# Weights loaded in later steps, head 1 turned before head 0's convolution, and products of zeros on TensorE around the first turns

### Which function is being tuned?

```python
kv = vr[:, :, :, None, :] * x2r[:, :, None, :, :]
y = jnp.fft.irfft(jnp.fft.rfft(kv, n=fft_size) * k_f[None, :, None, None, :], n=fft_size)[..., :L]
y = y + kv * skip
out = jnp.einsum('bhijl,bhil->bhjl', y, x1r)
...
probs = jax.nn.softmax(SOFTCAP * jnp.tanh(x @ w_gate / SOFTCAP), axis=-1)
_, idx = jax.lax.top_k(probs, TOPK)
...
for e in range(E):
    h = jax.nn.silu(x @ w1[e]) * (x @ w3[e])
    out = out + h @ w2[e] * weights[:, e:e + 1]
```

### What does the change do?

The first loads of weights no longer stand four at once in step 0: they go out one by one from step 2 and three in two steps from step 6, the last in step 13 instead of 12. The seven filler stores, which stood ahead of step 0, go out one in each of the steps 3 to 9. The load of the bias stands ahead of the load of head 0's Toeplitz matrix. On TensorE ten products of zeros stand ahead of head 0's turn and six behind it, and the bias and head 1's turn stand ahead of head 0's first convolution; head 0's skip rows stand between its two convolutions. VectorE takes the moments of head 2 ahead of head 0's products, and GpSimd takes the factors of heads 2 and 3 apart. ScalarE copies head 1's turned rows behind the skip matrix.

```diff
@@ sync
             pad_k(1)
-            load_toep(0)
             sp.dma_start(bias_rows[:, :, :], bass.AP(tensor=fside.tensor, offset=0,
                                                      ap=[[NH, H], [0, B], [1, NH]])).then_inc(s_bias, 16)
+            load_toep(0)
...
-            sp.wait_ge(s_filler, 1)
-            for n in range(SPARE):
+
+            def weights_by(t):
+
+                return max(0, t - 1 if t <= 5 else min(4 + (t - 5) * 3 // 2, 2 * E))
+
+            def spare_rows(n):
+                after(sp, s_filler, 1)
                 sp.dma_start(regions[E * CAP + n * P:E * CAP + (n + 1) * P, :], filler[:, :]).then_inc(s_fillw, 16)
...
-                for n in ((0, 1, 2, 3) if t == 0 else (t + 3,)):
-                    if n < 2 * E:
-                        load_weights(n)
+                for n in range(weights_by(t - 1), weights_by(t)):
+                    load_weights(n)
+                if 3 <= t < 3 + SPARE:
+                    spare_rows(t - 3)
@@ gpsimd
             skip_in(0)
-            rstd_of(2, 2)
+            rstd_of(2, 1)
             for t in range(H):
                 if t + 1 < H:
                     products(t + 1, 0)
+                if t == 0:
+                    rstd_of(3, 1)
@@ scalar
             normalise(1)
-            take_vc(1)
             act.wait_ge(s_bias_ps, 1)
...
             skip_matrix(0)
+            take_vc(1)
             normalise(2)
@@ vector
             first_stats(1)
+            first_stats(2)
             first_products(0)
             first_products(1)
-            first_stats(2)
             first_stats(3)
@@ tensor
-            pe.wait_ge(s_consts, 2)
...
+            def zeros(n):
+
+                for _ in range(n):
+                    pe.matmul(conv_ps[1][:, 0:P], kzero[:, :], kzero[:, :], start=True, stop=True)
+
+            pe.wait_ge(s_kzero, 1)
+            zeros(10)
+            pe.wait_ge(s_consts, 2)
             transpose_vc(0)
-            conv(0, 0)
+            zeros(6)
             pe.wait_ge(s_bias, 16)
             pe.transpose(mix_ps[:, 0:H], bias_rows[:, :, :].rearrange("h b i -> h (b i)"),
                          ident[0:H, 0:H]).then_inc(s_bias_ps, 1)
             transpose_vc(1)
+            conv(0, 0)
+            pe.wait_ge(s_bias_pp, 1)
+            skip_rows(0)
             conv(0, 1)
             transpose_vc(2)
-            pe.wait_ge(s_bias_pp, 1)
-            skip_rows(0)
```

### What does the profiler show before the change?

One profiled execution on the slowest core, in us unless ns is written; L12 is line 12 of the kernel. 1 busy time (PEld: TensorE's weight loads), 2 busy tenths in 40 slices (PEclk: granted clock), 3 DMA queues, 4 the chain that ended last, 5 costly groups with the idle time before them and its releaser, 6 DMA issues.

```text
span 354.9 us, 6351 instructions
## 1 busy us (share of the span) xinstructions
PE 324.2 (91%) x1463; PEld 230.6 (65%) x1464; DVE 215.2 (61%) x521; ACT 142.8 (40%) x384; POOL 174.8 (49%) x152
## 2 busy tenths in 40 slices
PE   1899799999999999977999999999999999999980
PEld 0344355555554545555888888888888888888860
DVE  4689799999999996784877343343234324423420
ACT  2363767667554235377372223222322322232220
POOL 5368678899999925752231333233223323332331
PEclk9999999999999999999999999999999999999996
DMA  5799957788872313643323323332242323223000
GB/s 152 219 262 350 353 180 222 246 236 220 244 229 71 103 63 97 201 93 59 59 32 59 63 39 50 56 58 32 52 61 38 51 49 59 34 46 59 3 2 0
DMA packets 37896, 39.99 MB, mean 113 GB/s; under 512 B 5360, under 2 KB 32752, under 8 KB 37872
## 3 DMA queue, kind: packets, MB, share of 16 engines
q1 hardware_dynamic: 29712, 30.36, 29.8%
q0 software_dynamic: 7152, 8.43, 14.1%
q10 hardware_dynamic: 1008, 0.92, 0.9%
HBM read 26.14 MB, written 16.56 MB: 120 GB/s over the span
## 4 chain that ended last, share of the span: by engine, by line
PE 59%; DVE 17%; issue 12%; DMA 5%; POOL 2%; ACT 1%; SPq 1%; POOLq 1%; DVEq 0%; ACTq 0%
PE conv_ps L1222 27%; PE rank_ps L1269 8%; PE gate_ps L1269 8%; DVE z L795 8%; PE conv_ps L1101 5%; PE mix_ps L1258 4%; DMA xr<-in_x_dram 2%; PE vc_ps L1149 2%; DVE mixT L801 2%; POOL regions L490 2%; DVE mix_ps L823 1%; DVE xn L811 1%; PE conv_ps L1200 1%; DMA regions<-rows,dest 1%; DMA xin<-regions 1%
## 5 line engine op out<-in xcount | busy, mean ns | idle before, releaser
L524 POOL DMA_INDIRECT out_dram<-ys,idx x39 | 61.5, 1576 | 135.9 <-ACT ys L716 76.0
L1101 PE MATMUL conv_ps<-kv,toep 128*128 128x512 f32 x192 | 89.0, 607 | 2.2 <-DVE kv L943 2.2
L1016 DVE COPY gT<-mix_ps 128x512 f32<-128x512 f32 x35 | 24.2, 692 | 92.4 <-PE mix_ps L1258 92.4
L1222 PE MATMUL conv_ps<-W13h,xTh 128*128 (+1 forms) x140 | 64.2, 458 | 1.5 <-DVE xTl L1001 1.5
L473 POOL TENSOR_TENSOR kv<-vcT 128x1024 f32<-128x1024 f32 x30 | 58.2, 1952 | 6.3 <-PE conv_ps L1101 4.7
L1101 PEld LDWEIGHTS conv_ps<-kv,toep 128*128 128x128 f32 x192 | 35.2, 193 | 37.7 <-issue 35.0
L1222 PE MATMUL conv_ps<-W13h,xTl 128*128 (+1 forms) x140 | 55.2, 394 | 0.0
L1222 PE MATMUL conv_ps<-W13l,xTh 128*128 (+1 forms) x140 | 55.0, 393 | 0.0
L795 DVE TENSOR_TENSOR z<-conv_ps,vcT 128x1024 f32<-128x1024 f32 x32 | 38.9, 1217 | 3.6 <-PE conv_ps L1101 3.5
L801 DVE TENSOR_REDUCE mixT<-z 128x128 f32<-128x1024 f32 x32 | 39.0, 1220 | 1.1
L490 POOL DMA_INDIRECT regions<-rows,dest x32 | 31.7, 990 | 8.3 <-issue 7.4
(11 more groups left out here) (174 smaller groups left out, 445.0 us busy)
## 6 DMA issues: line engine op xcount, KB each, us to landing
W<-in_L_ffn_w_dram SPq DMA_DIRECT2D x24, 512.0 KB
xin<-regions SPq DMA_DIRECT2D x39, 129.0 KB, 2.5
kpad<-in_L_xattn_k_dram SPq DMA_DIRECT2D x16, 128.0 KB, 3.8
toep<-kpad SPq DMA_DIRECT2D x16, 128.0 KB, 3.4
out_dram<-xn SPq DMA_DIRECT2D x16, 128.0 KB, 2.9
xr<-in_x_dram SPq DMA_DIRECT2D x14, 128.0 KB, 4.5
cr<-in_ctx_dram SPq DMA_DIRECT2D x14, 128.0 KB, 4.4
regions<-filler SPq DMA_DIRECT2D x12, 129.0 KB, 2.8
```

The source lines that it names most:

```text
L524: pool.indirect_dma_start(out=out_rows, out_offset=bass.IndirectOffsetOnAxis(ap=idx[q4][:, :], axis=0), in_=ys[q][:, :], in_offset=None, b ...
L1016: dve.tensor_copy(gT[:, q].rearrange("p m t -> p (m t)"), g).then_inc(s_gT, 1)
L1101: mm = pe.matmul(conv_ps[m][:, c * 512:(c + 1) * 512], toep[:, h % 3, (m - n) * P:(m - n + 1) * P], kv[:, h % 2, n].rearrange("p b j i -> ...
L1222: mm = pe.matmul(bank, x_part[:, r, m, :], w_part, start=(m == 0 and w_part is high and x_part is xTh), stop=(m == LB - 1 and x_part is xTl))
```

### How fast was the old version?

| | before |
|---|---|
| median of three runs | 357.0 us |
| profiled execution, its own time | 356.7 us |
| its span in the profile | 354.9 us |
| TensorE products, busy | 324.2 us (91%) |
| VectorE busy | 215.2 us (61%) |
| GpSimd busy | 174.8 us (49%) |
| ScalarE busy | 142.8 us (40%) |
| moved by DMA | 39.99 MB, mean 113 GB/s |

### Did it help?

The edit saved 1.5% of the run time.

| | before | after |
|---|---|---|
| median of six runs | 356.85 us (356.22 to 359.14) | 352.43 us (351.29 to 352.89) |
| ratio of the runs, 95% interval | | 0.985 (0.9821 to 0.988) |
| profiled execution, its own time | 356.7 us | 352.85 us |
| its span in the profile | 354.9 us | 351.1 us |
| TensorE / VectorE / GpSimd busy | 324.2 / 215.2 / 174.8 us | 329.7 / 216.3 / 176.8 us |

The change makes the kernel faster: the medians differ by 4.4 us, and the ratio times 357.0 us gives 351.6 us. The forecast was 353.8 us.

What follows compares the result with a forecast made beforehand. The prediction took nearly full VectorE and TensorE as the bound where the heads are mixed. It summed 1.8 us for the start and 1.4 us for the hole to 3.2 us, 357.0 to 353.8 us, range 352.0 to 356.4 (8 in 10).

Steps and rivals of the forecast that it cites:

- the limit: Where the kernel mixes 16 heads, VectorE and TensorE are nearly full, so an earlier head 0 or closed hole arrives nearly whole.
- The start: First term, at head 0's convolution: faster products and head 1's turn moved into the wait before it, counted as 1.8 us.
- The part for the faster clock: At head 0's convolution: TensorE, kept working beforehand, runs it mostly at full speed, about 1.8 us saved.
- the hole near 40 us: Second term: TensorE's 2.0 us wait for ScalarE's rows shrinks as weights and filler rows no longer crowd there, 1.4 us counted.
- the DMA engines near 1.0 of their time: In later steps: 3 MB of weights and 0.9 MB of filler bring queues from 0.83 and 0.84 near 1.0.
- the forecast's picture of the worst case: Later steps: two holes of 2.0 us, first experts delayed some 2 us, time about 358.5 us; chance of slower 0.09.
- the last weights would not hold the first experts: In the later steps: the last weights go out a step later, still ahead of the first expert's products.

### Why was the prediction right in its direction and wrong in its size?

The forecast was 353.8 us, 352.0 to 356.4, a gain of 3.2 us. The medians give a gain of 4.4 us, at the low edge of that range, and the ratio of 0.985 gives 351.6 us, below it. In what follows the lead is how much earlier than in the kernel before VectorE begins to multiply a head by its context, in one trace of each kernel.

- The main cause of the gain is that weights and filler rows left the first steps of the DMA queue. With the loads moved alone the kernel took 353.43 us, ratio 0.9894 (0.9841 to 0.9947); with the new start alone it took 357.61 us, ratio 1.0017 (0.9992 to 1.0041), which is no gain. Both together took 352.43 us; the intervals of that ratio (0.9821 to 0.988) and of the loads alone overlap, so the 1.0 us between them is not clear of the noise.
- The forecast took VectorE and TensorE, busy from 27 us on, for the limit, so that what head 0 begins earlier and a hole that closes would reach the end nearly whole. This step failed. Near 30 us the limit was the queue: with the new start alone the heads were 3.08 us ahead at head 2, and the rows of x were still used no earlier, at 34.44 us where the kernel before used them at 33.10; behind them the heads were 0.91 us late. With the loads moved too, the lead passed that place and grew to 5.90 us, but only 3.62 us of it reached the last head. Without the products of zeros the lead at head 2 was 1.41 us less and the time the same, 352.59 us.
- The start was to bring 1.8 us. This term was mis-sized: it brought 3.1 us of lead at head 2. The part for the faster clock was near: without the products of zeros the lead there is 1.41 us less. That figure is rough, as two traces with the same start and no zeros, the kernel before and the one with the loads moved alone, lie 1.01 us apart at head 2. The earlier skip rows of head 0 bring 0.4 us: with them put back behind its second convolution the lead there is 2.66 us. The rest, 1.25 us, is left for the new order of the turns and of what hangs on them; no run took it apart.
- Of the hole near 40 us, 1.4 of 2.0 us were counted. This term was mis-sized too, it was 2.8 us: the lead rose from 3.08 us at head 2 to 5.90 at head 6, and by 2.83 us with the loads moved alone. One wait of TensorE was taken for the whole, while VectorE idled 2.5 of the 9 us from 36 to 45 in the kernel before, and ScalarE had waited 8.2 us for x.
- That the moved loads would bring the DMA engines near 1.0 of their time from 60 to 100 us was right (0.99 and 1.04). For what follows from it the sum had no term of its own, and the forecast's picture of the worst case, two holes of 2.0 us and late experts, was not what came (its own terms make about 359.2 us, where it gave 358.5). The lead fell from 5.90 to 3.62 us. ScalarE waited 2.93 us for x and GpSimd 1.87 us for ScalarE; small instructions of VectorE on the experts' tables then met GpSimd's product u, two of them took 0.46 and 0.47 us longer, and 1.20 us of lead went there. TensorE idled longer for VectorE, and its clock fell to half for about 3.4 us, with 1.06 us of lead lost; that the idling made the clock fall is not shown. With the filler stores put back ahead of the first step no row of x was late in this stretch, all of 3.87 us of lead arrived, and the time was the same, 352.55 us.
- That the last weights would not hold the first experts was right: the lead is 3.62 us at head 13 and at head 15, and the span ends 3.8 us earlier.

So the errors were of both signs: 1.3 us too little for the start, 1.4 too little for the hole, 2.3 us of loss without a term of its own. That the forecast's 3.2 us lies close to the 3.6 us of lead left at the last head is luck: the errors cancelled. The trace of one execution carries 3.6 to 3.8 us of the gain; what makes it 4.4 us in the medians and 5.4 us by the ratio stays open. The other runs of the change are up to 1.6 us faster than the profiled one, and they were not traced. In the three runs of 351.29 to 352.01 us the mean granted clock was 0.991 to 0.994, in the three of 352.85 to 352.89 us, the profiled one among them, 0.985 to 0.989. That would fit a late fall of the clock in some runs and not in others, but does not show it.

### What carries over to other kernels?

Here an earlier start was worth nothing while a later load landed at a time that the bytes ahead of it in the queue set; look first at which rows stand behind bulk loads that nobody needs yet, and move those. Spread bulk over the steps with room, and add up what they will then hold: what left one crowd here made another. With the DMA engines at 0.99 and 1.04 of their time from 60 to 100 us rows of x came late; at 0.89 and 0.92, with the seven filler stores kept early, none did. So the filler stores gained and lost the same 2 us. To see where a gain goes, subtract the starts of one instruction per step in the two traces, engine by engine.

### What did the runs show of the hardware?

VectorE's scan of 8 elements took 0.62 us instead of 0.16, and its product of 32 elements 0.65 instead of 0.18, when GpSimd's product u was running; both ended within 0.05 us of u's end. With the filler stores put back ahead of the first step, where u ended before them, they took 0.16 and 0.18 us. With the loads moved alone u met another product of 32 elements, past, which took 0.55 us instead of 0.15 and ended 0.05 us after u. The Trainium skill, SBUF — State Buffer, section "Who interferes with whom", says that a VectorE instruction with two SBUF inputs contends with a GpSimd instruction that reads SBUF, and that the contention is an exclusive lock in which the order of issue decides who is blocked. All three small instructions read two SBUF tiles and began after u, and the traces agree with their 0.62, 0.65 and 0.55 us. A product of 32 elements with one input in PSUM, hpos, was not held: with the products of zeros left out it ran wholly beside u and took 0.19 us, as in the kernel before.

TensorE's granted clock fell to 0.50 in the middle of busy work, after idle stretches of 1.29 and 1.23 us with 7.1 us of work between them. In the two other profiles where it fell in these heads the idle stretches were 0.64 and 1.06 us (the loads moved alone) and 0.90 and 1.32 us (the skip rows put back). Where they were 0.86 us and less, without the products of zeros and with the filler stores put back ahead of the first step, no fall followed. That these waits are the cause was not shown by a run of its own.

A product of zeros of 128 columns in f32 leaves two records: sixteen products left 32, and nine at full clock took 2.17 us, 0.24 us each. The four records of head 0's first half of the convolution are thus two products, and the eight of its second half four, as the loops of the kernel have them.
